# A tenth one-hot table in three of seven blocks, the MLP of tiles 12 to 14 ahead of tile 15's later transposes, and z stores issued by two engines

### What does this kernel compute?

```python
e = jnp.stack([tbl_f[ids[:, f]] for f in range(26)], axis=1)
combined = jnp.concatenate([e, r_dense_x[:, None, :]], axis=1)
z = jnp.einsum('bfd,bgd->bfg', combined, combined)[:, TRIU_I, TRIU_J]
h = jnp.concatenate([z, r_dense_x], axis=1)
h = jnp.maximum(h @ W_top1 + b_top1, 0.0)
h = jnp.maximum(h @ W_top2 + b_top2, 0.0)
y = h @ W_top3
```

### What does the change do?

Table 2 (1250 rows, ten chunks of 125) joins the one-hot tables in blocks 4, 5 and 6, that is for tiles 9 to 14; these tiles gather 16 features instead of 17. Its raw copy has a buffer of its own, loaded behind the weights and split into its parts in tile 2; z, pairs, h1 and h2 lie in the raw tables' memory. In the gaps the second lookup, if any, stands behind the MLP piece. MLP batch 6 (tiles 12 and 13) runs whole around tile 15's second transpose unit, two pieces of batch 7 (tile 14) run ahead of its fourth unit, and two of the four z stores of tile 15 are issued by ScalarE.

```diff
-ONE_HOT = [0, 1, 4, 8, 9, 13, 17, 21, 23]
-ONE_HOT_ROWS = 1000
+ONE_HOT = [0, 1, 4, 8, 9, 13, 17, 21, 23, 2]
 GATHERED = [f for f in range(TABLES) if f not in ONE_HOT]
 FEATURES = ONE_HOT + GATHERED + [TABLES]
 NO = len(ONE_HOT)
 NG = len(GATHERED)
 CHUNKS = 8
-CROWS = ONE_HOT_ROWS // CHUNKS
+CROWS = 125
+
+CHUNKS_OF = [CHUNKS] * (NO - 1) + [10]
+FIRST_CHUNK = [sum(CHUNKS_OF[:k]) for k in range(NO + 1)]
...
-LOOKUPS = (TILES // 2 - 1) * NO
+BLOCKS = TILES // 2 - 1
+WIDE_BLOCKS = [4, 5, 6]
+TABLES_OF = [NO if b in WIDE_BLOCKS else NO - 1 for b in range(BLOCKS)]
+FIRST_LOOKUP = [sum(TABLES_OF[:b]) for b in range(BLOCKS + 1)]
+LOOKUP = [(b, k) for b in range(BLOCKS) for k in range(TABLES_OF[b])]
+LOOKUPS = len(LOOKUP)
 HEAD_LOOKUPS = 8
+
+SPLIT_AT = (2, 3)
...
+EARLY = 2
...
-    return 0 if t in (0, LAST) else NO
+    return 0 if t in (0, LAST) else TABLES_OF[(t - 1) // 2]
...
 def lookups_until(n):
-    gaps = GAPS * (LAST - 3) + 3
-    return min(LOOKUPS, HEAD_LOOKUPS + -(-n * (LOOKUPS - HEAD_LOOKUPS) // gaps))
+
+    due = [3 + GAPS * 2 * b for b in range(BLOCKS)]
+    if n <= due[0]:
+        return HEAD_LOOKUPS + -(-n * (TABLES_OF[0] - HEAD_LOOKUPS) // due[0])
+    for b in range(1, BLOCKS):
+        if n <= due[b]:
+            return FIRST_LOOKUP[b] + -(-(n - due[b - 1]) * TABLES_OF[b] // (due[b] - due[b - 1]))
+    return LOOKUPS
...
-        raw = sb("raw", [P, RAW_BUFS, CHUNKS * DIM])
-        pairs = sb("pairs", [PCHUNK, 2, PCHUNKS, BLOCK])
+        shared = sb("shared", [P, RAW_BUFS * CHUNKS * DIM])
+        raw_last = sb("raw_last", [P, CHUNKS_OF[-1] * DIM])
         dense_t = sb("dense_t", [P, DENSE_BUFS, BLOCK])
-        h1 = sb("h1", [P, N1, BLOCK])
-        h2 = sb("h2", [P, N2, BLOCK])
...
+        raw = shared[:].rearrange("p (r n) -> p r n", r=RAW_BUFS)
+        ends = [0]
+        for n in (2 * GCOLS * GROUPS, 2 * PCHUNKS * BLOCK, N1 * BLOCK, N2 * BLOCK):
+            ends.append(ends[-1] + n)
+        z = shared[:, ends[0]:ends[1]].rearrange("p (h c g) -> p h c g", h=2, c=GCOLS)
+        pairs = shared[0:PCHUNK, ends[1]:ends[2]].rearrange("p (h c n) -> p h c n", h=2, c=PCHUNKS)
+        h1 = shared[:, ends[2]:ends[3]].rearrange("p (c n) -> p c n", c=N1)
+        h2 = shared[:, ends[3]:ends[4]].rearrange("p (c n) -> p c n", c=N2)
...
         def load_table(eng, k):
-            src = tables[ONE_HOT[k]].rearrange("(p c) d -> p (c d)", c=CHUNKS)
-            r = k % RAW_BUFS
+            src = tables[ONE_HOT[k]].rearrange("(p c) d -> p (c d)", c=CHUNKS_OF[k])
             for a, b in ((0, WIDE), (WIDE, CROWS)):
-                eng.dma_start(raw[a:b, r, :], src[a:b, :]).then_inc(raw_loaded[r], 16)
+                if k == NO - 1:
+                    eng.dma_start(raw_last[a:b, :], src[a:b, :]).then_inc(raw_last_loaded, 16)
+                else:
+                    eng.dma_start(raw[a:b, k % RAW_BUFS, :], src[a:b, :]).then_inc(raw_loaded[k % RAW_BUFS], 16)
+
+        def raw_table(k):
+
+            return raw_last[0:CROWS, :] if k == NO - 1 else raw[0:CROWS, k % RAW_BUFS, :]
+
...
+        def store_z_sample(eng, t, s):
+
+            b = batch_of(t)
+            at = (t - BATCHES[b][0]) * GROUPS
+            row, col = s // PER_TILE * TILE_ROWS + s % PER_TILE * NF, s % PER_TILE * ZCOLS
+            eng.dma_start(z_dram[b][:, :, s, at:at + GROUPS],
+                          z[row:row + NF, t % 2, col:col + ZCOLS, :]).then_inc(z_stored[t % 2], 16)
+
...
-                at = (t - BATCHES[b][0]) * GROUPS
-                for s in range(SBLK):
-                    row, col = s // PER_TILE * TILE_ROWS + s % PER_TILE * NF, s % PER_TILE * ZCOLS
-                    sp.dma_start(z_dram[b][:, :, s, at:at + GROUPS],
-                                 z[row:row + NF, t % 2, col:col + ZCOLS, :]).then_inc(z_stored[t % 2], 16)
+                for s in range(SBLK // 2 if t == LAST else SBLK):
+                    store_z_sample(sp, t, s)
...
+            load_table(sp, NO - 1)
...
-            pool.iota(row_no_i[:], [[1, CHUNKS]], base=0, channel_multiplier=CHUNKS).then_inc(consts_made, 1)
+            for a, n in ((0, CHUNKS), (CHUNKS, CHUNKS_OF[-1])):
+                pool.iota(row_no_i[:, a:a + n], [[1, n]], base=0, channel_multiplier=n).then_inc(consts_made, 1)
...
-                    pe.wait_ge(lo_made, q + 1)
+                b, k = LOOKUP[q]
+                if b == 0 or k == NO - 1:
+                    pe.wait_ge(lo_made, k + 1)
                 if q > HEAD_LOOKUPS and q % 2:
                     spread((q + 1) // 2)
-                for c in range(CHUNKS):
+                chunks = CHUNKS_OF[k]
+                for c in range(chunks):
...
                 for g in range(GAPS):
                     products(t, g)
                     if g == 3 and t < LAST - 1:
-                        transposes(t + 1, 1)
-                        transposes(t + 1, 2)
-                    for q in gap_lookups(t, g):
+                        for u in range(1, len(t_units(t + 1))):
+                            transposes(t + 1, u)
+                    for q in gap_lookups(t, g)[:1]:
                         look_up(q)
                     if g == 1 and t < LAST:
                         transposes(t + 1, 0)
                     fill(t, g)
+                    for q in gap_lookups(t, g)[1:]:
+                        look_up(q)
                     if g == 3 and t == LAST - 1:
+                        for j in range(N1):
+                            mlp_piece(PAIRED - 1, j)
                         transposes(LAST, 1)
-                        for j in range(N1 - 1):
+                        for j in range(N1, PIECES):
                             mlp_piece(PAIRED - 1, j)
                         transposes(LAST, 2)
+                        for j in range(EARLY):
+                            mlp_piece(PAIRED, j)
                         transposes(LAST, 3)
-                        mlp_piece(PAIRED - 1, N1 - 1)
-            for j in range(N1, PIECES):
-                mlp_piece(PAIRED - 1, j)
-            for b in range(PAIRED, NB):
-                for j in range(PIECES):
-                    mlp_piece(b, j)
+            for j in range(EARLY, PIECES):
+                mlp_piece(PAIRED, j)
+            for j in range(PIECES):
+                mlp_piece(NB - 1, j)
...
+                    if (t, g) == SPLIT_AT:
+                        split_high(NO - 1)
...
-                    for q in gap_lookups(t, g):
+                        for u in range(1, len(t_units(nxt))):
+                            if act_copies(nxt, u):
+                                read_transposed(nxt, u)
+                    for q in gap_lookups(t, g)[:1]:
                         read_table(q)
                     if g == 1 and t < LAST:
                         read_transposed(nxt, 0)
                     fill(t, g)
+                    for q in gap_lookups(t, g)[1:]:
+                        read_table(q)
                     if g == 3 and t == LAST - 1:
-                        for j in range(N1 - 1):
+                        for j in range(PIECES):
                             read_piece(PAIRED - 1, j)
                         read_transposed(nxt, 2)
-                        read_piece(PAIRED - 1, N1 - 1)
+                        for j in range(EARLY):
+                            read_piece(PAIRED, j)
...
-            for j in range(N1, PIECES):
-                read_piece(PAIRED - 1, j)
-            for b in range(PAIRED, NB):
-                for j in range(PIECES):
-                    read_piece(b, j)
+            last = UNIT_NO["G", LAST, G_UNITS - 1]
+            act.wait_ge(ring_read_act, act_read_count(last))
+            act.wait_ge(ring_read_dve, dve_read_count(last))
+            for s in range(SBLK // 2, SBLK):
+                store_z_sample(act, LAST, s)
+            for j in range(EARLY, PIECES):
+                read_piece(PAIRED, j)
+            for j in range(PIECES):
+                read_piece(NB - 1, j)
...
+                n = chunks_before(q) + c
+                if n >= OH_BUFS:
+                    dve.wait_ge(one_hot_used, n - OH_BUFS + 1)
+                row = CHUNKS + c if LOOKUP[q][1] == NO - 1 else c
+                dve.tensor_scalar(one_hot[:, n % OH_BUFS, :], ids_bank(q)[0:CROWS, q % 2, :],
+                                  row_no[0:CROWS, row:row + 1], None, ALU.is_equal).then_inc(one_hot_made, 1)
...
+                    if (t, g) == SPLIT_AT:
+                        split_low(NO - 1)
...
```

More of the change, by code:

```diff
@@ L165, in by_act, with chunks_before @@
     return q < HEAD_LOOKUPS and c in ACT_CHUNKS
+def chunks_before(q):
+    return sum(CHUNKS_OF[k] for b, k in LOOKUP[:q])
 def act_made_count(q, c):
@@ L174, in dve_made_count @@
 def dve_made_count(q, c):
-    return CHUNKS * q + c + 1 - act_made_count(q, c)
+    return chunks_before(q) + c + 1 - act_made_count(q, c)
 def pair_rows():
@@ L199, in sem @@
             return ctx.enter_context(nc.semaphore(name))
-        tab_hi = sb("tab_hi", [P, NO, CHUNKS, DIM], F32R)
```

(116 more changed lines are left out.)

4 lines of the change are left out of this document (1 added, 3 removed).

### What did one profiled run look like?

How to read it: one execution, slowest core, us unless ns; L and a number is a source line. 1 busy time by engine, 2 the same in 40 slices (tenths; PEclk the granted TensorE clock), 3 DMA queues, 4 the chain that set the end, 5 groups by cost and what they waited for, 6 DMA issues and landing times.

```text
span 403.2 us, 13673 instructions
## 1 busy us (share of the span) xinstructions
PE 345.5 (86%) x5933; PEld 295.3 (73%) x5933; DVE 249.0 (62%) x578; ACT 176.3 (44%) x412; POOL 284.6 (71%) x299
## 2 busy tenths in 40 slices
PE   2777979978899999998999999999999868449697
PEld 1566768867788888887888788788888756337586
DVE  3974698877576878688867887788858410202100
ACT  3894606462726262524434353526262515121333
POOL 8887777777777777777777777777777777777000
PEclk9986689989999999999999999999999987957899
DMA  8994122443322434243424442252425242533020
GB/s 199 249 258 121 46 55 55 93 87 96 78 67 68 96 85 89 69 95 85 89 56 94 103 83 66 67 103 79 89 67 125 62 83 55 123 72 91 14 49 8
DMA packets 62753, 35.99 MB, mean 89 GB/s; under 512 B 51616, under 2 KB 56441, under 8 KB 62685
## 3 DMA queue, kind: packets, MB, share of 16 engines
q0 software_dynamic: 9280, 19.02, 18.8%
q1 hardware_dynamic: 52694, 15.44, 18.4%
q10 hardware_dynamic: 720, 0.66, 0.6%
HBM read 29.33 MB, written 5.76 MB: 87 GB/s over the span
## 4 chain that ended last, share of the span: by engine, by line
PE 44%; POOL 36%; issue 13%; DVE 3%; DMA 2%; POOLq 0%; ACT 0%; DVEq 0%
POOL rows L426 30%; PE table_out L471 9%; PE table_out L472 7%; PE ring L511 7%; PE mlp L527 7%; PE mlp L535 5%; POOL looked_up L426 5%; PE ring L493 4%; DVE one_hot L731 3%; DMA rows<-in_tbl,idx 2%; PE mlp L529 2%; PE spread_ids L437 1%; PE mlp L539 1%; POOLq L191 0%; POOL pick L411 0%
## 5 line engine op out<-in xcount | busy, mean ns | idle before, releaser
L426 POOL DMA_INDIRECT rows<-in_tbl,idx x272 | 260.8, 959 | 82.9 <-issue 82.3
L731 DVE TENSOR_SCALAR one_hot<-spread_ids,row_no 125x256 fp32r<-125x256 f32 x476 | 191.7, 473 | 10.8 <-PE table_out L472 5.7
L471 PE MATMUL table_out<-one_hot,tab_hi 125*128 125x256 f32 x472 | 127.6, 305 | 8.6 <-ACT one_hot L606 3.9
L472 PE MATMUL table_out<-one_hot,tab_lo 125*128 125x256 f32 x472 | 120.8, 290 | 0.0
L471 PEld LDWEIGHTS table_out<-one_hot,tab_hi 125*128 125x128 f32 x472 | 92.5, 196 | 17.9 <-issue 6.3
L472 PEld LDWEIGHTS table_out<-one_hot,tab_lo 125*128 125x128 f32 x472 | 93.0, 197 | 0.1
L749 DVE COPY raw<-ring 123x104 f32<-123x104 f32 x64 | 21.8, 340 | 88.6 <-PE ring L511 86.8
L511 PEld LDWEIGHTS ring<-ct 128*27 128x27 f32 x4096 | 46.8, 106 | 26.5 <-issue 20.4
L611 ACT COPY ct<-ring 128x1024 f32<-128x1024 f32 (+1 forms) x35 | 48.4, 1402 | 37.0 <-PE ring L493 37.0
L511 PE MATMUL ring<-ct 128*27 128x26 f32 x4096 | 56.2, 194 | 6.7 <-issue 3.3
L593 ACT COPY looked_up<-table_out 128x256 f32<-128x256 f32 x59 | 22.5, 381 | 76.5 <-PE table_out L472 76.2
(11 more groups left out here) (40 smaller groups left out, 181.0 us busy)
## 6 DMA issues: line engine op xcount, KB each, us to landing
z_dram<-raw SPq DMA_DIRECT2D x64, 87.8 KB
rows<-in_tbl,idx POOLq DMA_INDIRECT x272, 2.6
raw<-in_tbl SPq DMA_DIRECT2D x9, 448.0 KB
pairs<-z_dram SPq DMA_DIRECT2D x14, 117.0 KB
pairs<-z_dram SPq DMA_DIRECT2D x7, 104.0 KB
w_sb<-in_W_top SPq DMA_DIRECT2D x1, 702.0 KB
dense_t<-in_dense_cols ACTq DMA_DIRECT2D x5, 128.0 KB, 2.4
w_sb<-in_W_top SPq DMA_DIRECT2D x1, 512.0 KB
```

The costliest lines, as they stand in the source:

```text
L426: pool.indirect_dma_start(gathered_rows(t, f), None, tables[table], bass.IndirectOffsetOnAxis(ap=idx[:, t, table:table + 1], axis=0)).then ...
L471: pe.matmul(table_bank(q), tab_hi[0:CROWS, k, c, :], hot, start=(c == 0), stop=False)
L472: pe.matmul(table_bank(q), tab_lo[0:CROWS, k, c, :], hot, start=False, stop=(c == CHUNKS - 1)).then_inc(one_hot_used, 1)
L731: dve.tensor_scalar(one_hot[:, (q * CHUNKS + c) % OH_BUFS, :], ids_bank(q)[0:CROWS, q % 2, :], row_no[0:CROWS, c:c + 1], None, ALU.is_equa ...
```

### How fast was the old version?

| | |
|---|---|
| median of three executions | 404.15 us |
| lowest and highest | 402.4 and 406.69 us |
| the profiled execution: its time, its span | 405.01 us, 403.2 us |
| TensorE matmul busy | 345.5 us (86%) |
| VectorE busy | 249.0 us (62%) |
| ScalarE busy | 176.3 us (44%) |
| GpSimd busy | 284.6 us (71%) |
| granted TensorE clock, mean | 0.937 |

### Did it help?

The kernel now needs 2.8% more time.

The changed kernel took 414.87 us (median of 4 runs, 413.63 to 417.03), the kernel before 403.27 us in the same comparison (median of 4). The ratio is 1.0281, with a 95% interval of 1.0237 to 1.0325: 2.8% slower, where 393.4 us was forecast. Differences of a few us between profiled spans and medians in what follows are the scatter of single executions.

A forecast was written before the change was run, and what follows sets the result against it. The prediction took GpSimd's gathers to pace the kernel, with TensorE keeping pace. Gains of 7 (gathers), 2 (MLP order) and 1.8 us (stores) sum to 10.8 us, from 404.15 to about 393.4 us; 8 in 10 between 389.5 and 399.5 us.

The forecast's parts named there:

- the idle time before tile 15 absorb the lag: TensorE before tile 15: idle some 20 us between 312 and 363 us, absorbing a lag of several us behind the gathers.
- starts the last transposes 7 us sooner: Tile 15 on TensorE: the last transposes should start about 7 us sooner than 375.03 us.
- the 7 us forecast: GpSimd's pacing queue: six gathers removed (tiles 9 to 14), 6 x 1.26 = 7.6 us, less about 0.5 us for the preamble.
- the amount added in the full stretch: TensorE in tiles 7 to 12, where it is full: 30 added chunks, 7 us, plus the id spreads.
- the price of a chunk: TensorE's one-hot work: each added chunk taken at 0.24 us, the distance between chunk starts.
- the 2 us that the new order should bring: Tail: the MLP piece between tile 15's last transposes and products is gone; 2 us of it counted as gain.
- 1.8 us for stores on two queues: Tail: issuing the four z stores takes 3.54 us on one queue; two queues halve this, gaining 1.8 us.
- that the store chain sets the end: Tail: after the change TensorE waits for tile 15's pairs, so the store chain sets the end; no separate size given.
- The prediction's own way to slower: Tiles 7 to 15: full 0.28 us matmuls and VectorE's compares make lag outlast idle time; about 408 us; slower 0.04.

### Why was the prediction wrong?

**The main cause.** The change puts MLP pieces of tiles 12 to 14 ahead of tile 15's last transposes, and the added one-hot work has by then made TensorE so late that these pieces stand on the path. With the old order put back and everything else kept the kernel took 402.20 us instead of 414.87: the order costs 12.7 us there. With the tenth table left out as well it costs 1.3 us (404.86 against 403.57 us), which is within the noise of the two runs. The tenth table, in turn, costs nothing under the old order (402.20 against 403.57 us) and 10.0 us under the new one. The new formula for the lookups has a part in the lateness: with the old, even formula put back and everything else kept the kernel took 405.02 us. So any one of the three taken out brings 10 to 13 us back. The step that failed is the one that lets the idle time before tile 15 absorb the lag and starts the last transposes 7 us sooner: they started 10.0 us later, at 385.04 instead of 375.03 us.

In what follows a tile's end is the issue of its first z store.

**Right: the gathers.** Six gathers fewer end GpSimd's queue at 366.16 instead of 373.43 us, the 7 us forecast. It no longer mattered, because TensorE reached tile 15's last transposes only at 385.04 us; the gathers of their rows had ended 19 us before.

**Wrong: the amount added in the full stretch.** The prediction counted 30 chunks and 7 us. From the end of tile 6 to the end of tile 12 the trace has 246 chunks instead of 200: 30 of the new table and 16 that the new formula for the lookups took out of the earlier tiles. Their time was not saved there: both kernels end tile 6 within 0.9 us of each other. With the old, even formula put back in the changed kernel, the stretch shrank by 10.4 us (24 chunks fewer).

**Wrong: the price of a chunk.** It was taken as the 0.24 us between two starts on TensorE. Over the stretch it was 21.6 / 46 = 0.47 us: 0.31 us of busy time of TensorE (14.2 us in all, with the id spreads and some more transposes) and 0.16 us of idle time (7.4 us). A chunk also needs a compare of 0.40 us on VectorE; and at each second table TensorE waits for VectorE's last compare before it spreads the ids of the next two, 10.3 us of waits in the stretch where there had been 1.3. A TensorE busy for 97% of a stretch (120.41 of 124.31 us) had looked like the limit. With the compares of 102 chunks cut to half of their columns, 14 us of VectorE's work, the stretch was 6.3 us shorter, all of it TensorE's idle time. With 102 matmuls of TensorE left out, 12 us of work, it was 2.3 us shorter; but there the granted clock fell from 0.99 to 0.94 and TensorE's busy time by only 5.8 us, so how far TensorE's own work sets the pace is not shown. The page "VectorE: DVE Perf Modes" of the Trainium skill (section on the TRN2 errata) gives a VectorE operation from PSUM 120 cycles plus its N columns, divided by a perf-mode multiplier if there is one, at 0.96 GHz. Without a multiplier that makes an estimate of 0.39 us for 256 columns and 0.26 us for 128; this case's traces agree, with 0.404 and 0.266 us.

**Wrong with the new order: that the idle time absorbs the lag.** Its size was read well: TensorE was idle for 21.7 us between the end of tile 12 and tile 15's stores (63.95 us, 42.24 busy). Under the old order it does absorb the lag, and a far larger one than forecast: with the tenth table in and the order put back, tile 12 ended 20.4 us late (340.59 us) and tile 15's stores still began 4.1 us sooner than before (380.07 us). The way between took 39.5 us, with 16.2 us less idle time and 8.2 us less busy time, at a mean granted clock of 0.96 instead of 0.79 and with ten transposes fewer. With the new order it took 48.9 us, and the stores began 7.4 us later than before. Of the 9.4 us between the two, 6.5 us are work that the new order moved there, the last three pieces of tiles 12 and 13 (4.7 us) and two of tile 14 (1.8 us), which the old order runs after the products. Most of the rest is the first two pieces, which took 6.4 us at a mean granted clock of 0.55 instead of 4.0 us at 0.87. That part is not shown to be the order's: over all traces these two pieces took 3.96 to 5.26 us under the old order and 5.25 to 6.36 us under the new.

**Wrong: the 2 us that the new order should bring.** The forecast took away a piece between transposes and products and did not ask what the moved pieces had been covering. Before, they filled the 10.7 us in which z of tile 15 is stored and loaded back. Now TensorE runs out of work, waits 4.38 us, and does the last MLP at a lower clock. The windows of the changed kernel, from the first store to the pairs and from there to the end (columns: length, busy time and instructions of TensorE, its weight loads, VectorE, ScalarE and GpSimd, then granted clock, DMA share and GB/s):

```profile
391.54:401.70 10.16, 4.26 (x34) 3.36 (x32) 0.00 (x0) 1.62 (x5) 0.00 (x0) 0.91 0.33 55
401.70:412.40 10.70, 8.75 (x52) 8.04 (x52) 0.00 (x0) 2.46 (x7) 0.00 (x0) 0.76 0.00 0
```

and those of the kernel with the old order put back:

```profile
380.07:390.70 10.63, 10.44 (x71) 8.30 (x69) 0.00 (x0) 3.51 (x9) 0.00 (x0) 1.00 0.31 52
390.70:399.10 8.40, 6.45 (x54) 5.66 (x52) 0.00 (x0) 2.71 (x8) 0.00 (x0) 1.00 0.00 0
```

The same last batch takes 10.7 us at a mean granted clock of 0.76 and 8.4 us at 1.00: up to 406.58 us the clock was 0.50, that is 1.2 GHz, and after it 0.98, nearly all at 2.4 GHz. The other traces agree: the five with the new order wait 3.8 to 4.5 us for the pairs and take 9.95 to 10.7 us from there to the end, the three with the old order, the kernel before among them, don't wait and take 8.3 us. The page "TensorE: Matmul & The Clock Gate" of the Trainium skill (section "What's actually happening") says that the clock is halved by default and that activity releases it; the trace agrees for this batch, with half clock behind a wait of 4.38 us and full clock where there was none. The wait is not the only idle time that counts: without the tenth table the clock was at 0.83 already in the 9.9 us ahead of the pairs.

**Wrong: 1.8 us for stores on two queues.** The issue got shorter, 2.44 instead of 3.54 us, but from the first store's issue to the first load of pairs it is 6.00 us after the change and 5.99 us before. Over the seven kernels with two queues it is 5.68 to 6.01 us; for tile 14, whose four stores stay on one queue, it is 5.65 to 6.27 us in the same traces. So at most some 0.3 us, and no gain is shown. The load waits for the last store to land; it comes 3.55 us after the last issue ends, where it came 2.45 us after it before. What holds the landing was not tested.

**Right in kind: that the store chain sets the end.** TensorE does wait for the pairs. The forecast took that for the good case.

**The sum.** Tile 12 ends 22.4 us late; to tile 15's stores 15.0 us are won back (48.9 instead of 63.9 us); the way from the stores to tile 15's MLP takes 0.5 us less, since TensorE is free when the pairs land; the last batch with the final store takes 2.3 us more (10.7 against 8.3). 22.4 - 15.0 - 0.5 + 2.3 = 9.2 us, the difference between the profiled spans of 412.4 and 403.2 us. The prediction's own way to slower, compares of VectorE that hold TensorE up and a lag that outlasts the idle time, named one half of the mechanism. It priced it at 408 us and gave 4 chances in 100 to anything slower by over 1%, and it left the new order out, without which that lag did not outlast the idle time.

**Open.** Under the old order the tenth table brought 0.4% against the kernel before (ratio 0.9960, interval 0.9918 to 1.0001), not clear of noise, though GpSimd's queue gave up 7 us. There the last gather ends at 364.14 us, and TensorE starts the last ten transposes of tile 15 only at 371.54 us, without a wait, so TensorE and not the gathers sets tile 15; a version with cheaper chunks was not tried.

### What carries over to other kernels?

When work moves from a queue that sets the pace to engines that just keep up with it, price it by the loop the engines form together (here 0.47 us a chunk, against 0.24 us on the one engine that looked full), and count what is in the stretch after the change, because a new spreading formula can move other work there. Before moving filler work ahead of the last dependent step, ask what wait it fills now, and whether the engine will still be early when it gets there: the same reordering cost 12.7 us with TensorE 20 us late for tile 15, and 1.3 us, within the noise, without the tenth table. Two parts that are each worth about nothing can cost 3% together, so measure them apart.

### What did the runs show of the hardware?

- Two queues instead of one for four stores of 88 KB cut the issue time from 3.54 to 2.44 us; the time to the dependent load was 5.68 to 6.01 us in seven kernels with two queues, and 5.99 us before.
- VectorE's compare from PSUM costs 0.404 us at 256 columns and 0.266 us at 128: half of the columns saves a third.
- With an idle time of 3.8 to 4.5 us ahead of the last batch (five kernels) the batch took 9.95 to 10.7 us, without it (three kernels) 8.3 us; the mean granted clock in it was 0.76 in the changed kernel and 1.00 with the old order put back.
- With 102 matmuls left out of a stretch, 12 us of work, TensorE's busy time fell by 5.8 us, for the mean granted clock fell from 0.99 to 0.94.
